# A fused attention and ternary feed-forward layer on eight cores: order of the last DMA pieces, place of one pair's preparation, order of the weight quantisation

### What does this kernel compute?

```python
q, k, v = x @ w_q, x @ w_k, x @ w_v                  # head size 128
h = softmax(q @ k.T / sqrt(128)) @ v * head_dim_mask
x = layernorm(x + h @ w_o)

def weight_quant(w):                                  # one scale for a whole matrix
    s = 1 / clip(mean(abs(w)), 1e-5)
    return clip(round(w * s), -1, 1) / s
def act_quant(x):                                     # one scale for each row
    s = 127 / clip(max(abs(x), axis=-1), 1e-5)
    return clip(round(x * s), -128, 127) / s
def bitlinear(x, w): return act_quant(x) @ weight_quant(w).T

y = bitlinear(silu(bitlinear(x, w_gate)) * bitlinear(x, w_up), w_down)   # inner size 4096
out = layernorm(x + y)
```

### What does the change do?

Three edits and what they draw along. At the end of the kernel the DMA queue issues all ring pieces of the second last pair and then the pieces 8 to 21 of the last pair, where it had issued them in turn. The steps that prepare pair 1 (and only pair 1) stand earlier in the programs of all engines. The second pass over the gate and up weights goes row block by row block, with the four column blocks of a row in turn, so that of four chunks one comes from `keep` and three are loaded; and the reciprocals of the softmax row sums are taken a block of queries later.

```diff
@@ the second pass over the weights
-for _c in range(4):
-    for _w in (0, 1):
-        for _r in range(NHC):
+for _w in (0, 1):
+    for _r in range(NHC):
+        for _c in range(4):
             CH.append((2, _w, _r, _c))
 KEPT = range(NGU1 - 16, NGU1)
-MOVED = range(NGU1, NGU1 + 16)
+MOVED = range(NGU1, NGU2, 4)
@@ the DMA queue (sp_program)
-                    if (g, i) == (3, 0) and p + 1 < NP:
+                    if (g, i) == ((3, 0) if p else (2, 4)) and p + 1 < NP:
                         turn_x(p + 1, 0)
-                    if (g, i) == (3, 3) and p + 1 < NP:
+                    if (g, i) == ((3, 3) if p else (3, 0)) and p + 1 < NP:
                         turn_x(p + 1, 1)
...
-        n_z = 8
         for c in range(n_d, 28 * (NP - 1)):
             d_piece(c)
-            d_last(n_z)
-            n_z += 1
-        for j in range(n_z, 22):
+        for j in range(8, 22):
             d_last(j)
@@ GpSimd (pool_program)
             if i in MOVED:
-                src = keep[i - MOVED[0]]
+                src = keep[(i - MOVED[0]) // 4]
...
-                if g == 2 and p + 1 < NP:
+                if g == 2 and 1 <= p and p + 1 < NP:
                     rstd(0)
...
                 for n, k in enumerate(KG.get((p, g), ())):
+                    if (p, g, n) == (0, 1, 2):
+                        rstd(0)
                     w_shift(ND1 + 2 * k)
@@ VectorE (dve_program)
             if (p, g, n) == (1, 0, 1):
+                row_inv(NQB - 2)
                 row_inv(NQB - 1)
...
-                if (g, n) == (2, 0 if p else 1):
+                if (g, n) == (2, 0):
                     pre_max()
-                if (g, n) == (2, 2):
+                if (g, n) == (2, 2 if p else 1):
                     pre_scale(r)
-                if (g, n) == (2, 3):
+                if (g, n) == (2, 3 if p else 2):
                     pre_xf(r, 0)
-                if (g, n) == (3, 0):
+                if (g, n) == ((3, 0) if p else (2, 4)):
                     pre_xf(r, 1)
...
-                if j == 12 and b >= 1:
-                    row_inv(b - 1)
+                if j == 12 and b >= 2:
+                    row_inv(b - 2)
@@ ScalarE (act_program)
-                        if (g, j) == (2, min(p, 1)):
+                        if (g, j) == ((1, 3), (2, 1), (2, 1))[p]:
                             norm(0, xp, "xa")
```

### What did one profiled run look like?

The page is one execution under the profiler, slowest core; times in us unless marked ns, Lnnn a source line. Parts: engine busy times, 40 slices in busy tenths (PEclk is TensorE's granted clock), DMA queues, the critical chain, the costliest instruction groups (busy, mean ns, idle before and its releaser), DMA issues.

```text
span 1682.8 us, 26203 instructions; the slowest of 8 cores (1649.3 to 1682.8 us)
## 1 busy us (share of the span) xinstructions
PE 1606.6 (95%) x7094; PEld 802.8 (48%) x7094; DVE 1194.3 (71%) x1831; ACT 690.4 (41%) x930; POOL 684.8 (41%) x621
## 2 busy tenths in 40 slices
PE   6999999999799999999999999999999999999986
PEld 4766566654344444444444444444444444444442
DVE  2388877756889786676776867677767768676554
ACT  1278788887731122223333232333233332323241
POOL 1255699426659643232415243232324152322310
PEclk9888988889999999999999999999999999999998
DMA  9989299966988797989898989899898979898973
GB/s 299 301 279 318 90 286 299 295 202 190 285 208 206 180 233 183 226 211 236 205 250 217 239 208 228 220 243 238 209 249 197 254 209 243 208 231 243 222 198 116
DMA packets 303068, 385.15 MB, mean 229 GB/s; under 512 B 175952, under 2 KB 200400, under 8 KB 302032
## 3 DMA queue, kind: packets, MB, share of 16 engines
q1 hardware_dynamic: 300768, 365.12, 82.9%
q0 software_dynamic: 2160, 18.35, 3.4%
HBM read 297.40 MB, written 46.14 MB: 204 GB/s over the span
## 4 chain that ended last, share of the span: by engine, by line
PE 79%; DMA 5%; DVE 5%; issue 4%; ACT 3%; SPq 2%; POOL 1%; DVEq 0%; ACTq 0%; POOLq 0%
PE ps_y L1731 20%; PE ps_a L1789 18%; PE ps_m L1758 15%; PE ps_a L1758 7%; PE ps_m L1528 4%; PE ps_y L1613 3%; PE ps_a L1647 3%; PE ps_y L1625 3%; DMA dring<-dwd 2%; PE ps_a L1747 2%; DMA xts<-xT 1%; DMA out<-xr 1%; DVE mpar L837 1%; PE ps_a L1580 1%; PE ps_y L1808 1%
## 5 line engine op out<-in xcount | busy, mean ns | idle before, releaser
L1758 PE MATMUL ps_m<-wu,xqA 128*128 128x512 fp8e4 x1360 | 345.2, 383 | 1.6 <-DVE h L1011 1.6
L1433 ACT COPY sgb<-ps_a 128x512 f32<-128x512 f32 x156 | 91.5, 586 | 472.0 <-PE ps_a L1789 471.9
L1731 PE MATMUL ps_y<-dring,hs 128*128 128x512 fp8e4 x960 | 249.1, 381 | 12.7 <-DMA dring<-dwd 12.5
L702 POOL TENSOR_TENSOR hs<-hqT 128x512 f16<-128x512 f16 x60 | 67.3, 1155 | 412.1 <-DMA hqT<-hf 379.3
L837 DVE TENSOR_REDUCE mpar<-ps_m 128x1 f32<-128x512 f32 x256 | 167.8, 685 | 89.4 <-PE ps_m L1528 86.2
L1026 DVE TENSOR_TENSOR sgb<-ps_a,sgb 128x512 f32<-128x512 f32 x156 | 107.3, 688 | 151.1 <-ACT sgb L1433 110.8
L1758 PEld LDWEIGHTS ps_m<-wu,xqA 128*128 128x128 f16 x1360 | 132.8, 99 | 165.6 <-issue 10.9
L1731 PE MATMUL ps_y<-dring,hqT 128*128 128x512 fp8e4 x716 | 184.3, 380 | 5.2 <-DVE xr L1031 5.2
L1426 ACT ACTIVATE sgb<-sgb,sgu 128x512 f32<-128x512 f32 x156 | 112.7, 723 | 165.7 <-DVE sgb L1026 165.7
L1758 PE MATMUL ps_a<-wu,xqA 128*128 128x512 fp8e4 x688 | 172.9, 380 | 1.5 <-DVE h L1011 1.5
L1016 DVE TENSOR_REDUCE hmx<-h 128x1 f32<-128x1024 f32 x128 | 156.1, 1220 | 13.2
(11 more groups left out here) (178 smaller groups left out, 2639.3 us busy)
## 6 DMA issues: line engine op xcount, KB each, us to landing
dring<-dwd SPq DMA_DIRECT2D x425, 256.0 KB, 5.5
tring<-tgd SPq DMA_DIRECT2D x52, 768.0 KB, 6.9
wst<-wdT SPq DMA_DIRECT2D x52, 512.0 KB, 6.7
wst<-wgT SPq DMA_DIRECT2D x48, 512.0 KB, 5.9
wst<-wuT SPq DMA_DIRECT2D x48, 512.0 KB, 6.0
xp<-x SPq DMA_DIRECT2D x32, 512.0 KB, 11.4
x1d<-xp SPq DMA_DIRECT2D x32, 512.0 KB, 6.1
xr<-x1d SPq DMA_DIRECT2D x30, 512.0 KB, 7.6
```

The costliest lines, as they stand in the source:

```text
L1433: s.copy(sgb[j][:], bank).then_inc(sm["ga"], 1)
L1731: m = pe.matmul((y0, y1, y0, y1, y0, y1, y0)[i], lhs, w[:, 0 if q == 0 and z in range(12, 16) else k % 4, :], start=(k == 0 and i in (0, 1 ...
L1758: m = pe.matmul(u_bank[i % 3], xqA[p % 2][:, t, ic, :], wu8[:, ic, half(g, n)], start=(ic == 0), stop=(ic == NHC - 1))
```

### How fast was the old version?

| what | value |
|---|---|
| time, median of 3 runs | 1682.85 us (1681.52 to 1683.65) |
| the profiled execution: its own time | 1684.34 us |
| its span on the slowest core (core 7) | 1682.8 us |
| spans of the other cores | 1649.3 to 1678.8 us |
| granted TensorE clock, cores 0 to 3 and 4 to 7 | 0.988 and 0.957 |
| busy: TensorE matmul, VectorE, ScalarE, GpSimd | 95%, 71%, 41%, 41% |
| VectorE busy, 500 to 560 us | 51.88 us |
| GpSimd busy, 200 to 300 us | 95.0 us |
| DMA rate in the slices from 126 to 294 us (42 us each) | 318, 90, 286, 299 GB/s |

### What was predicted before the run?

The prediction took TensorE, busy 95% of the span, to bound the kernel. Gains of 5 us (tail), 3.5 us (pair 1) and 0.5 us (weights) summed to 9 us, so 1674 us, range 1667 to 1681.5 us.

### What happened to the run time?

About level: a run takes 0.48% less time than it did.

| | before | with the change |
|---|---|---|
| time, median | 1681.52 us | 1674.05 us |
| ratio to before, 95% interval | | 0.9952 (0.9935 to 0.9969) |
| span of the profiled execution, slowest core | 1682.8 us (core 7) | 1668.4 us (core 6) |
| core 7 | 1682.8 us | 1663.9 us |

A forecast was written before the change was run, and what follows sets the result against it.

The forecast's parts named there:

- the first (the tail): At the kernel's end: issuing the second last pair's ring pieces first shortens TensorE's waits for them; 5 us gained.
- the second (pair 1): At the start of pair 1: the second transpose of normalised x lands 5 us sooner; 3.5 us gained.
- the third (the order of the weights): In attention: spreading the kept chunks evens the DMA load and drops no work; 0.5 us gained.
- The strongest way to a slower result: GpSimd waits for VectorE's pair 1 statistics, delaying weights: some 12 us wait, 1686 us; slower by over 0.2%: chance 0.07.

### Why the prediction came out right in its total, and where its parts were wrong

The forecast was 1674 us, and 1674.05 us was measured. That the total fits so well is luck. Of its three terms the first (the tail) was too small, the second (pair 1) could not be found again, and the third (the order of the weights) had the wrong sign; the errors partly cancelled.

**The tail: mechanism right, term too small.** The step was that TensorE waits for ring pieces of the second last pair because pieces needed later travel between them, and that 5 us would be gained. With the new order of the last pieces alone the kernel was 8.5 us faster (ratio 0.9949, interval 0.9931 to 0.9966), as much as with the whole change (0.9952). This is the main cause of the measured gain. With the whole change the stretch from the last product of gate and up to the end fell from 55.7 to 65.4 us on the different cores to 52.1 to 52.5 us on all of them. Two things were left out. The 5.2 us of waiting taken for an undisturbed core came from a stretch that began too late; from that core's own last product on it was 7.8 us. And the waits cost twice: on core 7 they fell by 8.9 us, and the matmuls around them had run at a granted clock of 0.87 and 0.95, against 1.00 after the change, which was 4.4 us more. The granted clock fell to the lower level of 1.2 GHz twice there, behind two waits of 2.1 and 2.0 us and around the longest of 3.4 us: two matmuls took 1.06 and 1.01 us, against 0.59 us behind a single wait of 1.05 us. The Trainium skill, page "TensorE: Matmul & The Clock Gate", section "HAM oscillation — how this bites in real kernels", describes waits for DMA between bursts of matmuls that let the clock fall to its lower level; by that rule the trace agrees.

**Pair 1: the wait fell, the gain did not come.** The step was that the second transpose of the normalised x, which the first matmul of pair 1 needs, lands 5 us sooner and that 3.5 us of it last. With this part alone the kernel took 1669.95 us against 1670.56 us (ratio 1.0003, interval 0.9982 to 1.0024). The wait for the transpose did fall, on core 7 with the whole change from 8.1 to 2.1 us. But TensorE then reached the next products before VectorE had freed their banks: it waited 3.0 us for the product `h` of gate and up at 453 us and 3.8 us for `xp`, the output projection's, at 469 us, where it had waited 0 and 0.5 us. The prediction named VectorE's load there and left it 1.5 of the 5 us; it took all of it, as far as the interval can tell. (The 52 of 60 us busy that it named are from 500 to 560 us; in the 60 us from 444 us on it was 51.2 us.)

**The weight order: the wrong sign.** The step was that spreading the kept chunks evens the DMA load, drops no work and brings 0.5 us; no row gave that size. Alone the new order, with the later reciprocals that belong to it, made the kernel 4.0 us slower (ratio 1.0024, interval 1.0008 to 1.0040). In attention TensorE had waited for no weight, so a more even load had nothing to give it. In exchange nine weight loads moved ahead of the four small transfers of the softmax row sums in the one queue. These left 17 us later (175.8 instead of 158.8 us on core 2), ScalarE waited 7.6 us to overwrite their source, and TensorE 7.0 us for ScalarE, at a clock of 0.56 in that stretch. With the whole change but the row sums put back ahead of the loads, the fourth attention block (block 3) took again 37 us on all cores, instead of 38 to 45 us, and the kernel was 0.79% faster than before (ratio 0.9921, interval 0.9896 to 0.9946). The Trainium skill, page "DMA: Bandwidth & Descriptors", section "Queues, rings and completion order", says that within the issuing engine's row each DMA engine takes up descriptors in the order of its ring. The trace agrees in both kernels: on core 2 a 512-byte transfer behind large loads took up to 15.4 us from issue to landing before and up to 14.7 us after the change. So it is the later start that cost, and not a longer way.

**Why this did not show in the total.** Measured one by one on a second chip, the parts add up to a ratio of 0.9976; the whole change had 0.9952 (0.9935 to 0.9969) on the first. The intervals of the parts together leave the sum open by about 0.003 (an estimate), so part of the difference can be chance. A second reason is likely, but argued and not shown: the time is that of the slowest core, and on the first chip that was one of cores 4 to 7 with either kernel, at a mean clock of 0.955 to 0.961. Their attention blocks take longer (block 2: 35.5 to 35.8 us before, against 34.3 us), so the row sums had more time; in the profiled executions ScalarE's wait was 1.4 to 4.6 us there against 6.1 to 7.6 us on cores 0 to 3, and block 3 grew by 1.0 to 5.3 us against 5.1 to 8.0 us. On a third chip the whole change measured 1.0001 (0.9975 to 1.0026), and without the new order 0.9941 (0.9919 to 0.9964). In the four of its ten executions in which no core had a lower clock the whole change was about 3 us slower than without the new order and about 7 us faster than the kernel before; in the other six two or more cores had a lower clock, and it took 1666.68 to 1671.17 us. The strongest way to a slower result had named late weight work on GpSimd; the cost came from the same edit, but through the queue.

What stays open is whether the stall in block 3 brings that lower clock on. In the profiled execution on the third chip two neighbouring cores stayed at 0.81 through the rest of attention after it. On the first chip cores 0 to 3 had three stretches of about 15 us at 0.81 between 200 and 310 us with the whole change, where before two of them had one and two none. But with the new order alone, on the second chip, all cores had the stall and none this clock.

### What carries over to other kernels?

A queue that one engine fills in order is part of the critical path even when the DMA load is light: before a reordering of large loads, list the small transfers behind them and who waits for each. Put what is needed first at the front, at the end of the kernel too, where nothing hides a late piece. And count a short repeated wait of TensorE with the slower matmuls behind it; an early start in front of an engine that is nearly full only moves the wait.

### What did the runs show of the hardware that was not expected?

Which core is the slowest differs from chip to chip. On the first it was one of cores 4 to 7 in all five executions of the changed kernel; on the other two it changed from one execution to the next.

The lower clock of 0.81 could come to two neighbouring cores alone: on the third chip cores 4 and 5 had it from 230 to 260 us, while cores 6 and 7 of the same die had 1.00.

Issuing the four row-sum transfers of 512 bytes took the queue 2.4 us on core 2 of the kernel before, when the DMA engines were 10% busy, but 7 to 9 us behind a run of large loads (7.23 us before, 8.72 us after the change): a small transfer pays for the big ones ahead of it already at its issue.

With the old order block 3 was not free of stalls either: with the new tail alone three of the eight cores took 42.1 to 43.5 us for it. On core 0, with 43.5 us, VectorE's reciprocal of the same row sums was what waited, which the change takes a block later:

```profile
DVE rinv L884 <- DMA rinv<-rsrow: 4.3, 1, 4.3
PE ps_m L1534 <- DVE mcol L840: 4.2, 1, 4.2
```
